# The aggregation over graph edges: windows written out one by one, and a loop over quads of windows

## The chip, the cores and the metric

One core of a Trainium2 chip runs the whole program in one launch. The metric is the device time of that launch in microseconds (us). Engines are named as the profile names them: PE is TensorE (PEld its weight loads), DVE is VectorE, ACT is ScalarE, POOL is GpSimd, SP is SyncE.

## The reference, cut to what matters

The reference is a network of eight blocks over 3125 nodes of 256 features and 53125 edges. The function that is changed computes a sum over the edges that end in a node. It is called three times: twice in the first block, once in the seventh.

```python
# _L0_gnn_ref, twice (W1a/W1b, then W2a/W2b)
def _gin_conv(x, src, dst, n, W1, b1, gamma, beta, W2, b2):
    agg = jax.ops.segment_sum(x[src], dst, num_segments=n)
    h = x + agg
...
# _L3_gnn_ref
    msg = t[etype, src]
    agg = jax.ops.segment_sum(msg, dst, num_segments=h.shape[0])
    return jax.nn.relu(agg + bias)
```

## The kernel before, in words

At the start the kernel sorts the edges by the node tile (128 nodes) of their destination. The sorted slots form `WT` = 440 **windows** of 128 edges, and each window belongs to one node tile. `m.lo1` holds each edge's destination within its tile, `m.src1` and `m.rel1` the row of the table to fetch for it, and `m.tn1` each window's tile number. A **quad** is `Q` = 4 windows.

`aggregate(nc, m, table, index)` does four things for every window w, each on its own engine and in its own queue:

- GpSimd (L631) gathers the window's 128 rows of 256 floats from `table` in HBM into one of 32 row buffers in `wide` (`m.BB`). From window 32 on it first waits until window w - 32 is summed.
- VectorE (L125, in `one_hot_rows`) makes one-hot matrices `S`, destination within the tile against edge, eight windows in one operation of 128x1024. It has room for 32 windows and works `LEAD` = 2 groups of eight ahead.
- TensorE (L643) multiplies `S` by the rows into one of eight PSUM banks. It waits for the one-hots, for the add of window w - 8, and for the gather.
- VectorE (L670) adds the bank to the node tile in `m.AGG`. The tile's number comes from a register: every eight windows `tile_registers` loads eight numbers from `m.tn1`, without a range check.

The counters `summed` (TensorE), `added` and `hot` (VectorE) and one `gathered` for each row buffer tie the engines together. All 440 windows are written out in the program, with constants in every wait and every address.

Other stages of the kernel have the same four steps in looped form: two of the graph attention (gathers L1452 and L1568, index copies L1427 and L1544) and one of the edge update (gathers L2186, adds L2260). They use `pipeline`, which writes `R` quads out in a loop body and shifts each step by its lead, and `NodeTiles`, which loads eight tile numbers every second quad with a range check of each (`node_tiles`). In them ScalarE copies the indices of a quad to a fixed place, `idx`, so that the gathers' addresses are constants inside the loop.

Of the kernel before, what the change touches and what calls it, by code (L numbers as in the profile page):

```python
# [16 lines left out]
ALU = mybir.AluOpType  # L17
# [4 lines left out]
I32 = mybir.dt.int32  # L22
# [3 lines left out]
P = 128  # L26
D = 256
KD = D // P
N = 3125
NT = -(-N // P)  # L30
# [5 lines left out]
Q = 4  # L36
WT = -(-((E + NT * (P - 1)) // P) // Q) * Q
# [18 lines left out]
class Chain:  # L56
# [8 lines left out]
    def step(self, ins):  # L65
        ins.then_inc(self.sem, 1)
        self.k += 1
        self.eng.wait_ge(self.sem, self.base + self.k)
# [31 lines left out]
def view(buf, off, *shape):  # L100

    n = 1
    for s in shape:
        n *= s
    v = buf[:, off:off + n]
    if len(shape) == 2:
        v = v.rearrange("p (a b) -> p a b", b=shape[1])
    if len(shape) == 3:
        v = v.rearrange("p (a b c) -> p a b c", b=shape[1], c=shape[2])
    return v  # L110


def tile_at(buf, t, a=0, b=D):

    return buf[:, bass.ds(t, 1), a:b].rearrange("p o d -> p (o d)")


def bcast(col, shape):
    return col.unsqueeze(len(col.shape)).to_broadcast(shape)


def one_hot_rows(v, m, S, rows):

    n = S.shape[1]
    return v.tensor_tensor(S, m.iota[:].unsqueeze(1).to_broadcast([P, n, P]), bcast(rows, [P, n, P]), ALU.is_equal)  # L125

# [16 lines left out]
def pipeline(eng, ring, *steps, total=QUADS):  # L143

    rounds = total // ring - 1

    def turn_of(q):
        for ahead, step in steps:
            if 0 <= q + ahead < total:
                step(q + ahead, (q + ahead) % ring, (q + ahead) // ring)  # L150

    assert all(0 <= ahead <= ring for ahead, _ in steps)
    for q in range(-max(ahead for ahead, _ in steps), 0):
        turn_of(q)
    with eng.Fori(0, rounds) as i:
        for u in range(ring):
            for ahead, step in steps:
                step(i * ring + (u + ahead), (u + ahead) % ring, i + (u + ahead) // ring)
    for q in range(rounds * ring, total):
        turn_of(q)  # L160
# [444 lines left out]
                                          m.PS[:, s, 0:D].rearrange("p (k n) -> p k n", k=KD)).then_inc(ps_used, 1)  # L605


def tile_registers(nc, eng, tn):

    return nc.values_load_multi_w_load_instructions(  # L610
        tn, engines=[eng.engine], min_val=0, max_val=NT - 1,
        skip_runtime_bounds_check_because="a count of node tiles started, less one: tile 0 starts at slot 0, and there are NT")[1]


def aggregate(nc, m, table, index):

    with Stage(nc) as st:
        hot, summed, added = (st.sem(s) for s in ("hot", "summed", "added"))
        R = 8
        RT = R * Q  # L620
        gathered = st.sems("gathered", RT)
        rows = view(m.BB, 0, RT, D)
        S = view(m.BB, RT * D, RT, P)
        block = st.block()

        @block.gpsimd
        def _(pool):
            for w in range(WT):
                if w >= RT:
                    pool.wait_ge(summed, w - RT + 1)  # L630
                nc.gpsimd.indirect_dma_start(rows[:, w % RT, :], None, table,  # L631
                                             bass.IndirectOffsetOnAxis(ap=index[:, w:w + 1], axis=0)
                                             ).then_inc(gathered[w % RT], 16)

        @block.tensor
        def _(pe):
            for w in range(WT):
                if w % (2 * Q) == 0:
                    pe.wait_ge(hot, w // (2 * Q) + 1)
                if w >= 2 * Q:  # L640
                    pe.wait_ge(added, w - 2 * Q + 1)
                pe.wait_ge(gathered[w % RT], w // RT * 16 + 16)
                nc.tensor.matmul(m.PS[:, w % (2 * Q), 0:D], S[:, w % RT, :], rows[:, w % RT, :], start=True, stop=True  # L643
                                 ).then_inc(summed, 1)

        @block.vector
        def _(dve):
            v = nc.vector
            EIGHT = 2 * Q
            LEAD = 2  # L650

            def hots(k):
                if k * EIGHT >= RT:
                    dve.wait_ge(summed, (k + 1) * EIGHT - RT)
                at = k * EIGHT % RT
                one_hot_rows(v, m, S[:, at:at + EIGHT, :], m.lo1[:, k * EIGHT:(k + 1) * EIGHT]).then_inc(hot, 1)

            for k in range(LEAD):
                hots(k)
            for k in range(WT // EIGHT):  # L660
                if k + LEAD < WT // EIGHT:
                    hots(k + LEAD)
                tiles = tile_registers(nc, dve, m.tn1[0:1, k * EIGHT:(k + 1) * EIGHT])
                for s in range(EIGHT):
                    w = k * EIGHT + s
                    dve.wait_ge(summed, w + 1)
                    if w:
                        dve.wait_ge(added, w)
                    at = tile_at(m.AGG, tiles[s])
                    v.tensor_tensor(at, at, m.PS[:, s, 0:D], ALU.add).then_inc(added, 1)  # L670


def store_table(nc, m, src, table, sums=None):
# [261 lines left out]
def gin(nc, m, a):  # L935
    zT = view(m.BB, 0, KD, NP)
    layernorm(nc, m, m.X, m.XN)
    turn(nc, m, m.XN, m.XT)
    batch_stats(nc, m, m.XT, a["L0_gnn_g0"], a["L0_gnn_b0"])
    normalise_nodes(nc, m, m.XT, m.XN)  # L940
    for conv, last in (("1", False), ("2", True)):
        store_table(nc, m, m.XN, m.table)
        aggregate(nc, m, m.table, m.src1)
        turn(nc, m, m.AGG, m.XT)
        linear_features(nc, m, m.XT, a[f"L0_gnn_W{conv}a"], a[f"L0_gnn_b{conv}a"], zT)
        batch_stats(nc, m, zT, a[f"L0_gnn_g{conv}"], a[f"L0_gnn_bt{conv}"])
        gin_output(nc, m, zT, a[f"L0_gnn_W{conv}b"], a[f"L0_gnn_b{conv}b"], last)
# [371 lines left out]
def graph_attention(nc, m, a):  # L1319
# [87 lines left out]
    with Stage(nc) as st:  # L1407
# [3 lines left out]
        gathered = st.sems("gathered", R * Q)  # L1411
        S = view(m.WS, 0, RS * Q, P)
        off = view(m.WS, RS * Q * P, RS * Q * P // 2).bitcast(BF16).rearrange("p (u e) -> p u e", e=P)
# [1187 lines left out]
def relations(nc, m, a):  # L2601
# [119 lines left out]
    with Stage(nc) as st:  # L2721
# [3 lines left out]
        def _(dve):  # L2725
            nc.vector.memset(m.AGG[:], 0.0)

    aggregate(nc, m, m.table_rel, m.rel1)
    with Stage(nc) as st:
        loaded, dstep = st.sem("loaded"), st.sem("dstep")  # L2730
# [262 lines left out]
```

## Time and profile before

| | us |
|---|---|
| median of 3 runs (7795.36 to 7812.67) | 7796.52 |
| the profiled execution's own time | 7795.36 |
| its span in the profile | 7793.7 |
| TensorE busy | 5231.8 |
| VectorE busy | 3546.0 |
| GpSimd busy | 3404.6 |
| ScalarE busy | 1486.0 |

The profile shows one execution. Times within it count from the start of its span. "L631" is line 631 of the kernel. In a row of the costliest groups the part behind the bar gives the busy time, the mean of one instruction in ns, and the idle time of the engine just before these instructions with what ended it. The profile infers the releaser of a wait; where it names an instruction that was done long before, as `residual<-in_x` in the middle of the program, the releaser was another.

### The profile page before, as it was taken

The numbers are of one execution on the slowest core, as the hardware profiler recorded it, in microseconds if no ns is written. First come the engines' busy times: TensorE is split into PE (matmuls) and PEld (weight loads), VectorE is DVE, ScalarE is ACT, GpSimd is POOL, SyncE is SP. The second block draws the span as 40 slices with busy tenths as digits, with TensorE's granted clock in tenths as the row PEclk, the third lists the DMA queues.
The fourth block names the chain that finished last, engine by engine and source line by source line (L and its number), as shares of the span: only waits on it lengthen the run. The fifth ranks groups of instructions, "written<-read, shape, count | busy, mean of one in ns | idle before, by whom it ended". The sixth has DMA issues, their size and how long they took to land. (4 is left out here: it accounts for less than half of the span.)

```text
span 7793.7 us, 88075 instructions
## 1 busy us (share of the span) xinstructions
PE 5231.8 (67%) x17714; PEld 3100.8 (40%) x17715; DVE 3546.0 (45%) x8494; ACT 1486.0 (19%) x3917; POOL 3404.6 (44%) x3528
## 2 busy tenths in 40 slices
PE   2265566566567577767775499499998476665545
PEld 0012223333334233345654487355555343332244
DVE  7387334334345466655665011455555422243412
ACT  0001000200032366721112122222323111000011
POOL 0711777367500266656660554255550110477422
PEclk9587666657688699977776799699999657766667
DMA  3101333233300000022330575233330032333235
GB/s 146 51 4 32 94 91 92 66 92 93 74 13 0 21 1 1 2 71 80 81 84 5 159 222 184 66 89 90 89 87 17 17 105 95 109 92 95 56 116 174
DMA packets 402784, 596.29 MB, mean 77 GB/s; under 512 B 130985, under 2 KB 305641, under 8 KB 401577
## 3 DMA queue, kind: packets, MB, share of 16 engines
q0 software_dynamic: 147584, 361.63, 16.8%
q1 hardware_dynamic: 255018, 232.69, 10.0%
q8 instruction: 59, 0.97, 0.1%
q14 instruction: 123, 1.01, 0.0%
HBM read 472.89 MB, written 121.17 MB: 76 GB/s over the span
## 5 line engine op out<-in xcount | busy, mean ns | idle before, releaser
L643 PE MATMUL ps<-wide 128*128 128x256 f32 x2640 | 1207.2, 578 | 745.1 <-issue 456.1
L631 POOL DMA_INDIRECT wide<-table,src x880 | 889.2, 1010 | 788.1 <-ACTq L94 429.1
L643 PEld LDWEIGHTS ps<-wide 128*128 128x128 f32 x2640 | 578.8, 262 | 1373.6 <-issue 840.5
L670 DVE TENSOR_TENSOR sums<-sums,ps 128x256 f32 x1320 | 554.9, 420 | 1188.3 <-PE ps L643 545.4
L631 POOL DMA_INDIRECT wide<-table_rel,rel x440 | 454.8, 1034 | 386.2 <-ACTq L94 218.4
L2186 POOL DMA_INDIRECT work<-table,work x440 | 450.4, 1024 | 367.6 <-PE ps L2223 223.0
L1568 POOL DMA_INDIRECT wide<-table_gat,work x440 | 467.6, 1063 | 293.7 <-ACT work L1544 152.8
L1452 POOL DMA_INDIRECT work<-table_max,work x440 | 434.0, 986 | 252.9 <-issue 137.5
L1471 PE MATMUL ps<-wide,work 128*128 128x512 f32 x880 | 492.3, 643 | 0.0
L1435 ACT ACTIVATE wide<-ident,work 128x128 f32<-128x128 f32 x1320 | 398.1, 387 | 6.2 <-DMA work<-table_max,work 3.9
L458 PE MATMUL ps<-wide 128*128 128x440 f16 x832 | 248.2, 387 | 217.6 <-issue 89.1
L1599 PE MATMUL ps<-wide,work 128*128 128x260 f32 x880 | 342.1, 545 | 76.8 <-DVE sums L1670 61.0
L593 PE MATMUL ps<-ident,work 128*128 128x128 f32 x650 | 112.8, 336 | 377.4 <-ACT work L582 374.6
L1500 DVE TENSOR_REDUCE work<-ps 128x16 f32<-128x2048 f32 x110 | 252.0, 2291 | 191.2 <-issue 142.4
L489 POOL DMA_INDIRECT rec<-sums,record x256 | 248.4, 970 | 198.3 <-DMA sums<-in_edge_attr 123.9
L2215 PE MATMUL ps<-work,wide 64*128 64x256 f32 x880 | 310.4, 433 | 0.0
L1469 PE MATMUL ps<-identb,work 128*128 128x512 bf16 x440 | 181.8, 413 | 187.8 <-ACT work L1438 171.5
L1670 DVE TENSOR_TENSOR sums<-sums,ps 128x260 f32 x440 | 186.6, 424 | 261.0 <-DMA work<-table_max,work 94.6
L2214 PE MATMUL ps<-wide 128*128 x880 | 300.7, 424 | 0.5 <-issue 0.4
L582 ACT COPY work<-sums 128x256 f32 x100 | 33.1, 402 | 1329.0 <-PEq L586 1328.5
L1745 POOL MEMSET work<- 128x400 f32 (+2 forms) x3 | 1.6, 517 | 642.4 <-ACTq L94 642.4
L1599 PEld LDWEIGHTS ps<-wide,work 128*128 128x128 f32 x880 | 216.1, 265 | 145.0 <-DVE sums L1670 76.4
(429 smaller groups left out, 9266.8 us busy)
## 6 DMA issues: line engine op xcount, KB each, us to landing
wide<-in_L_ffn_W SPq DMA_DIRECT2D x64, 1024.0 KB
wide<-in_L_ffn_expert_w SPq DMA_DIRECT2D x90, 256.0 KB
table_rel<-wide SPq DMA_DIRECT2D x20, 1024.0 KB
work<-rows_in SPq DMA_DIRECT2D x62, 256.0 KB
rows_out<-work SPq DMA_DIRECT2D x62, 256.0 KB
work<-rec SPq DMA_DIRECT2D x110, 136.0 KB
wide<-table,src POOLq DMA_INDIRECT x880
rec<-work POOLq DMA_DIRECT2D x6, 2176.0 KB
```

What stands on the lines that cost most here:

```text
L631: nc.gpsimd.indirect_dma_start(rows[:, w % RT, :], None, table, bass.IndirectOffsetOnAxis(ap=index[:, w:w + 1], axis=0)).then_inc(gathered ...
L643: nc.tensor.matmul(m.PS[:, w % (2 * Q), 0:D], S[:, w % RT, :], rows[:, w % RT, :], start=True, stop=True).then_inc(summed, 1)
L670: v.tensor_tensor(at, at, m.PS[:, s, 0:D], ALU.add).then_inc(added, 1)
L1435: nc.scalar.mul(diag[:, k * Q + s, h, :], m.ident[:], rows[:, u * Q + s, h:h + 1])
L1452: nc.gpsimd.indirect_dma_start(rows[:, q, :], None, m.table_max, bass.IndirectOffsetOnAxis(ap=idx[:, q:q + 1], axis=0)).then_inc(gathered[ ...
L1471: mm = nc.tensor.matmul(at, S[:, k * Q + s, :], diag[:, k * Q + s].rearrange("p h e -> p (h e)"), start=False, stop=True)
L1500: v.reduce_max(top[:, half * Q:(half + 1) * Q, :], m.PS[:, half * Q:(half + 1) * Q, :].rearrange("p s (h e) -> p s h e", h=H), AX).then_in ...
L1568: nc.gpsimd.indirect_dma_start(rows[:, q, :], None, m.table_gat, bass.IndirectOffsetOnAxis(ap=idx[:, q:q + 1], axis=0)).then_inc(gathered[ ...
L1599: te.matmul(m.PS[:, 4 + s, 0:RW], S[:, u * Q + s, :], rows[:, u * Q + s, :], start=True, stop=True).then_inc(summed, 1)
L2186: nc.gpsimd.indirect_dma_start(rows[:, k, 0:D], None, m.table, bass.IndirectOffsetOnAxis(ap=idx[:, u * Q + s:u * Q + s + 1], axis=0)).then ...
L2214: te.matmul(at, ST[:, k, :], tile_at(by_src, tiles[s]), start=True, stop=False)
L2215: mm = te.matmul(at, attT[0:EA, k, :], wa, start=False, stop=True)
```

## The change

`aggregate` takes the looped form of the other stages. A loop body covers 8 quads (`R` = 8) and is run 12 times through `pipeline`, and the last 14 quads are written out behind it. ScalarE gets a queue that copies the four index columns of a quad into `idx` in `m.WS`, once the quad eight back is summed. GpSimd waits for that copy once per quad and then starts four gathers. One-hots are made for a quad at a time (128x512), three quads ahead of the adds. The adds take their tile numbers from `NodeTiles`, with range checks. TensorE waits for the one-hots of each quad. `tile_registers` goes away. The row buffers (32), the PSUM banks (8) and the arithmetic stay.

```diff
-            for w in range(WT):
-                if w >= RT:
-                    pool.wait_ge(summed, w - RT + 1)
-                nc.gpsimd.indirect_dma_start(rows[:, w % RT, :], None, table,
-                                             bass.IndirectOffsetOnAxis(ap=index[:, w:w + 1], axis=0)
-                                             ).then_inc(gathered[w % RT], 16)
+            def indices(j, u, r):
+                act.wait_ge(summed, (j + 1) * Q)
+                nc.scalar.copy(idx[:, u * Q:(u + 1) * Q], index[:, bass.ds(j * Q, Q)]).then_inc(indexed, 1)
+            pipeline(act, R, (0, indices))
...
+            def gather(j, u, r):
+                pool.wait_ge(indexed, j + 1)
+                pool.sem_inc(issue, 1)
+                for q in range(u * Q, (u + 1) * Q):
+                    nc.gpsimd.indirect_dma_start(rows[:, q, :], None, table,
+                                                 bass.IndirectOffsetOnAxis(ap=idx[:, q:q + 1], axis=0)
+                                                 ).then_inc(gathered[q], 16)
+            pipeline(pool, R, (0, gather))
...
+            def sums(j, u, r):
+                pe.wait_ge(hot, j + 1)
+                for s in range(Q):
+                    q = u * Q + s
+                    pe.wait_ge(added, j * Q + s + 1)
+                    pe.wait_ge(gathered[q], r * 16 + 16)
+                    nc.tensor.matmul(m.PS[:, u % 2 * Q + s, 0:D], S[:, q, :], rows[:, q, :], start=True, stop=True
+                                     ).then_inc(summed, 1)
+            pe.sem_inc(summed, R * Q)
+            pipeline(pe, R, (0, sums))
...
-            def hots(k):
-                if k * EIGHT >= RT:
-                    dve.wait_ge(summed, (k + 1) * EIGHT - RT)
-                at = k * EIGHT % RT
-                one_hot_rows(v, m, S[:, at:at + EIGHT, :], m.lo1[:, k * EIGHT:(k + 1) * EIGHT]).then_inc(hot, 1)
...
+            def hots(j, u, r):
+                dve.wait_ge(summed, (j + 1) * Q)
+                one_hot_rows(v, m, S[:, u * Q:(u + 1) * Q, :], m.lo1[:, bass.ds(j * Q, Q)]).then_inc(hot, 1)
+            def add(j, u, r):
+                tiles = node_tile.of(j, u)
+                for s in range(Q):
+                    dve.wait_ge(summed, (j + R) * Q + s + 1)
+                    dve.wait_ge(added, 2 * Q + j * Q + s)
                     at = tile_at(m.AGG, tiles[s])
-                    v.tensor_tensor(at, at, m.PS[:, s, 0:D], ALU.add).then_inc(added, 1)
+                    v.tensor_tensor(at, at, m.PS[:, u % 2 * Q + s, 0:D], ALU.add).then_inc(added, 1)
+            dve.sem_inc(added, 2 * Q)
+            node_tile = NodeTiles(nc, dve, m.tn1)
+            pipeline(dve, R, (3, hots), (0, add))
```

## Rows read from the trace of the kernel before

**Rows 1.** The page's costliest groups: the changed function's matmuls, gathers and adds.

```profile
L643 PE MATMUL ps<-wide 128*128 128x256 f32 x2640 | 1207.2, 578 | 745.1 <-issue 456.1
L631 POOL DMA_INDIRECT wide<-table,src x880 | 889.2, 1010 | 788.1 <-ACTq L94 429.1
...
L670 DVE TENSOR_TENSOR sums<-sums,ps 128x256 f32 x1320 | 554.9, 420 | 1188.3 <-PE ps L643 545.4
L631 POOL DMA_INDIRECT wide<-table_rel,rel x440 | 454.8, 1034 | 386.2 <-ACTq L94 218.4
```

**Rows 2.** Line L631's instructions: shortest/median/longest ns, first and last start.

```profile
L631 POOL DMA_INDIRECT wide<-table_rel,rel x440: 951/957/1990, 6701.9 to 7323.6; - x147
```

**Rows 3.** Timeline of POOL in call one: start, us taken, engine, instruction [idle before].

```profile
1182.62 0.95 POOL L631 DMA_INDIRECT wide<-table,src  x1 [0.30 <-issue]
1183.88 1.80 POOL L631 DMA_INDIRECT wide<-table,src  x1 [0.30 <-issue]
```

**Rows 4.** Timeline of DVE in the same stretch.

```profile
1183.30 0.42 DVE L670 TENSOR_TENSOR sums<-sums,ps 128x256 f32 x1 [0.21 <-PE ps L643]
1183.63 1.22 DVE L125 TENSOR_TENSOR wide<-iota,lo 128x1024 f32<-128x1024 f32 x1
1184.77 0.41 DVE L670 TENSOR_TENSOR sums<-sums,ps 128x256 f32 x1
...
1189.53 1.22 DVE L125 TENSOR_TENSOR wide<-iota,lo 128x1024 f32<-128x1024 f32 x1
```

**Rows 5.** What POOL waited for before L631: us, times.

```profile
  PE ps L643: 158.3, 311
  DMA residual<-in_x: 49.1, 53
  DMA normed<-rows_out,back: 30.2, 21
```

**Rows 6.** Stretches, adds (L670) alone: length, busy (count), granted clock, DMA share, GB/s.

```profile
785.00:825.00 40.00, 3.35 (x8) 0.54 0.36 103
905.00:945.00 40.00, 19.76 (x47) 0.88 0.32 91
...
1105.00:1145.00 40.00, 3.37 (x8) 0.50 0.36 102
...
7238.00:7278.00 40.00, 20.75 (x50) 0.88 0.31 90
```

**Rows 7.** Looped gathers: two groups, one line's instructions, one line's waits (L1452).

```profile
L2186 POOL DMA_INDIRECT work<-table,work x440 | 450.4, 1024 | 367.6 <-PE ps L2223 223.0 <-issue 140.6 <-ACT work L2159 4.1
L1452 POOL DMA_INDIRECT work<-table_max,work x440 | 434.0, 986 | 252.9 <-issue 137.5 <-ACT work L1427 115.4
...
L1568 POOL DMA_INDIRECT wide<-table_gat,work x440: 952/957/6757, 3377.0 to 4091.5; - x147
...
  issue: 137.5, 386
```

**Rows 8.** Line L1544, the index copies of a looped stage.

```profile
L1544 ACT COPY work<-src x110: 176/193/198, 3376.0 to 4085.8; 128x4 int32 x96, 128x4 int32<-128x4 int32 x14
```

**Rows 9.** Line L125, one-hots of both sizes.

```profile
L125 DVE TENSOR_TENSOR work<-iota,lo x220: 676/684/721, 2652.3 to 4095.4; 128x512 f32<-128x512 f32 x110
...
L125 DVE TENSOR_TENSOR wide<-iota,lo x165: 1216/1218/1268, 746.9 to 7308.4; 128x1024 f32<-128x1024 f32 x165
```

**Rows 10.** Timeline of DVE in the edge update's looped stage.

```profile
5209.96 1.22 DVE L2251 TENSOR_TENSOR work<-work,ps 128x1024 f32<-128x1024 f32 x1 [2.96 <-PE ps L2215]
5213.22 0.42 DVE L2260 TENSOR_TENSOR sums<-sums,ps 128x257 f32 x1 [2.03 <-issue]
5213.80 1.56 DVE L2260 TENSOR_TENSOR sums<-sums,ps 128x257 f32 x3 [0.15 <-DVE sums L2260]
...
5217.39 1.22 DVE L2251 TENSOR_TENSOR work<-work,ps 128x1024 f32<-128x1024 f32 x1 [0.83 <-PE ps L2215]
5218.52 2.11 DVE L2260 TENSOR_TENSOR sums<-sums,ps 128x257 f32 x4
```

More of the change, by code:

```diff
@@ L605, in _ @@
                                           m.PS[:, s, 0:D].rearrange("p (k n) -> p k n", k=KD)).then_inc(ps_used, 1)
[L608 to L612, printed above, removed]
 def aggregate(nc, m, table, index):
     with Stage(nc) as st:
-        hot, summed, added = (st.sem(s) for s in ("hot", "summed", "added"))
+        indexed, hot, summed, added, issue = (st.sem(s) for s in ("indexed", "hot", "summed", "added", "issue"))
@@ L619, in aggregate, with _ @@
         R = 8
[L620 to L623, printed above, removed]
+        gathered = st.sems("gathered", R * Q)
+        rows = view(m.BB, 0, R * Q, D)
+        S = view(m.BB, R * Q * D, R * Q, P)
+        idx = view(m.WS, 0, R * Q).bitcast(I32)
         block = st.block()
+        @block.scalar
+        def _(act):
+            def indices(j, u, r):
+                act.wait_ge(summed, (j + 1) * Q)
+                nc.scalar.copy(idx[:, u * Q:(u + 1) * Q], index[:, bass.ds(j * Q, Q)]).then_inc(indexed, 1)
+            pipeline(act, R, (0, indices))
@@ L635, in _ @@
+            pipeline(pool, R, (0, gather))
         @block.tensor
         def _(pe):
[L637 to L644, printed above, removed]
+            def sums(j, u, r):
[6 more added lines that the diff above has]
+                                     ).then_inc(summed, 1)
@@ L648, in _ @@
             v = nc.vector
-            EIGHT = 2 * Q
-            LEAD = 2
-            def hots(k):
-                if k * EIGHT >= RT:
-                    dve.wait_ge(summed, (k + 1) * EIGHT - RT)
-                at = k * EIGHT % RT
-                one_hot_rows(v, m, S[:, at:at + EIGHT, :], m.lo1[:, k * EIGHT:(k + 1) * EIGHT]).then_inc(hot, 1)
[L658 to L668, printed above, removed]
+            def hots(j, u, r):
[6 more added lines that the diff above has]
+                    dve.wait_ge(added, 2 * Q + j * Q + s)
                     at = tile_at(m.AGG, tiles[s])
-                    v.tensor_tensor(at, at, m.PS[:, s, 0:D], ALU.add).then_inc(added, 1)
+                    v.tensor_tensor(at, at, m.PS[:, u % 2 * Q + s, 0:D], ALU.add).then_inc(added, 1)
+            dve.sem_inc(added, 2 * Q)
+            node_tile = NodeTiles(nc, dve, m.tn1)
+            pipeline(dve, R, (3, hots), (0, add))
 def store_table(nc, m, src, table, sums=None):
```

## The prediction

> **What bounds the kernel now.** The page's costliest groups come first, because the changed function owns three of them: its matmuls (L643), its gathers (L631, two calls on `table`, one on `table_rel`) and its adds (L670) [rows 1]. Each of the three calls handles 440 windows. The reader is to see that no engine is full: over the three calls GpSimd's gathers are busy 889.2 + 454.8 = 1344.0 us and VectorE's adds 554.9 us. The last call's gathers start from 6701.9 to 7323.6 us, 621.7 us or 1.413 us a window [rows 2]; the calls are alike, so some 1.87 ms of the program hang on the change.
>
> Next, GpSimd in order of time [rows 3]. A gather that nothing disturbs takes 0.96 us and the next starts 0.30 us later, 1.26 us a window. That floor is 440 x 1.26 = 555 us a call. Two things lie on top of it. The gathers' mean is above 0.957 us: 1344.0 - 1320 x 0.957 = 81 us over the three calls, and the rows show where: the gather at 1183.88 took 1.80 us while the one-hot operation of VectorE ran from 1183.63 [rows 3, 4]. And GpSimd waits for a free row buffer: 158.3 + 49.1 + 30.2 = 237.6 us before 385 gathers, whatever releaser the profile names [rows 5]; less the 0.30 us each of them has anyway (117 us), 121 us. Floor and surcharges give 1665 + 81 + 121 = 1867 us, which is three times 622. So GpSimd sets the pace, except where the 32 row buffers are full.
>
> Why they fill is in the table of stretches [rows 6]. VectorE completes 8 adds in 785 to 825 us and 8 in 1105 to 1145 us, against 32 that the gathers deliver in 40 us. In such a crawl the granted clock is 0.50 to 0.54, TensorE's lower level of 1.2 GHz for nearly all of it. Afterwards there are stretches of catching up, 47 adds in 40 us at 0.88. I marked ten of these (nine of 40 us and one of 20 us; the first and the last stand there): together 484 adds in 380 us, 0.785 us each. What starts a crawl the trace doesn't say.
>
> VectorE's own limit now: from one one-hot (1183.63) to the next (1189.53) eight adds fit in, 5.90 us, 0.74 us a window [rows 4]. The catching up runs close to that limit.
>
> **The change part by part.**
>
> GpSimd. 440 written-out gathers become a loop of 8 quads. The looped gathers of L1452 have the same form, and their idle time put down to issue is 137.5 us before 386 gathers, 0.356 us against 0.304 us [rows 7]: at most 386 x 0.052 = 20 us a call for loop and waits, and nothing if those are one-off. I take 5 us a call. The Trainium skill, page "Runtime: NRT & Kernel Launch", section "Instruction fetch mechanics", says that a taken branch out of the fetched pages stops the engine for a fetch, which speaks against a loop. With 12 branches a call the 20 us above would be 1.7 us each at most; by that rule the sum would be up to 3 x 15 = 45 us higher.
>
> ScalarE is idle in these calls and now copies four index columns per quad, 110 copies of 0.193 us [rows 8]. The copy stands alone on its queue. It waits until the quad eight back is summed completely, where a single gather waited for its own buffer, so the ring holds 28 to 32 windows instead of 32. While buffers are free this costs nothing; at each of some twelve fillings up to 4 x 1.26 = 5 us are lost. I take 2 us each, 24 us; bounds 0 and 60.
>
> One-hots. 55 operations of 1.218 us a call become 110 of 0.684 us [rows 9], 67 to 75 us of VectorE. What they do to the gathers matters more. Looped neighbours with 0.684 us one-hots have mean gathers of 0.986 us (L1452) and 1.024 us (L2186) [rows 7], 13 and 29 us a call above 0.957 us, against 27 us now. Those stages run other VectorE work too. I take 19 us: 8 us less a call, 24 us in all; bounds +6 and -42. The Trainium skill, page "SBUF — State Buffer", section "Who interferes with whom", says that a VectorE operation with two SBUF inputs contends with a GpSimd instruction that reads SBUF, exclusively and to its end. The 1.80 us gather agrees, and by it shorter operations give shorter stretchings.
>
> Adds. The looped adds of L2260 have exactly the new form, `NodeTiles` with its range checks included. Where the tiles are in registers, the first add starts 1.13 us after the start of the preceding 1.22 us operation (5217.39 to 5218.52); where eight tile numbers are read and checked, it starts 3.26 us after (5209.96 to 5213.22) [rows 10]. Within a quad adds start 0.57 us apart. With the 0.684 us one-hot ahead of them in place of 1.22 us I put the two turns at 0.6 and 3.26 us, since the reading is work of the sequencer and goes on under a short operation as under a long one. Eight windows are then 3.26 + 0.6 + 2 x (3 x 0.57 + 0.34) = 7.96 us, 0.34 us being from the last add to the one-hot as now (1183.30 to 1183.63) [rows 4]: 1.00 us a window.
>
> That is under GpSimd's 1.26 us, so in steady flow it is hidden by the gathers, and eight PSUM banks cover a pause of 3.3 us. It isn't hidden in catching up: 0.785 us become 1.00 us. In the ten stretches 380 us then do 380 adds instead of 484. A hundred windows more stay in the ring, and the next crawl fills it that much sooner. Each is 1.26 us of waiting GpSimd: 104 x 1.26 = 131 us at most. Some of it is worked off later at the difference of 1.26 and 1.00 us, before the next crawl; I take 60%, 79 us. Bounds: 0, if crawls don't fall behind catching up, and 131.
>
> TensorE has the same matmuls; its `hot` wait now counts quads, three ahead of the adds, as much as two groups of eight nearly were. `sem_inc(issue)` and two more semaphores to clear are below 1 us a call.
>
> Sum: loop 15 + ring 24 - stretched gathers 24 + slower catching up 79 = +94 us; I shade the ring and catching up by 15 us, since both count the same full ring. +79 us on the profiled execution's 7795.4 us is 7874 us, and its median lies 1.2 us higher: **7875 us**.
>
> **The rivals.**
>
> *Only GpSimd's pace counts (faster).* If the full ring costs as much as before, only the stretched gathers change, up to -42 us: 7755 us. It decides if the catching up needs no more than 1.26 us a window. For it: GpSimd is behind a full ring in only 121 of 1867 us. Against: that is just what 484 adds in 380 us bought. Within this case is the stronger form, that VectorE's steadier pace keeps TensorE from crawling: all 121 us back, 7650 us.
>
> *The changes cancel.* Loop and ring near nothing, catching up 20 to 40 us against 24 to 42 saved: 7780 to 7820 us. For it: everything added stands on engines with idle time.
>
> *It becomes like its looped neighbour (much slower).* The gathers of L1568, same loop and same ring, start from 3377.0 to 4091.5 us, 714.5 us [rows 7], 93 us more than a call now. Three times that: 8075 us. For it: pauses of 3.3 us on VectorE and waits of a whole quad make TensorE idle more often, and crawls may grow with that. Against: VectorE there has the weighting and exponents as well. Intermediate lengths, two crawls more a call at about 20 us, give 7990 us.
>
> *The loop's branch stalls*, and nothing else costs: all of the 20 us a call worked out above, 60 us, 7856 us, inside my range; I give it no chance of its own beside the forecast, which it would not be told apart from by time.
>
> **How the numbers follow.** The forecast case, slower by 0.4 to 1.7% (7825 to 7930 us), has 0.54; much slower 0.18; cancel 0.12; GpSimd's pace and no crawls 0.16. A run can tell 0.3% (23 us) from no change. So faster 0.16, same 0.12, slower 0.72. The range 7765 to 8010 us leaves out the far ends of both outer cases, about 2 in 10 together.
>
> **What would show it.** Right: adds per 40 us of catching up fall from about 50 to about 40; the eight-window cycle of adds is near 8 us; gathers take about 1.00 us in the mean; GpSimd's idle time before them, now partly put down to the index copy, grows by some 80 us over the three calls; crawls stay about as many. Wrong: catching up as quick as now, or crawls of another number or length. That last is what the trace explains least, and it is the likeliest cause of a miss.

## The result: 3.4% slower, and where the time went

| | before | after |
|---|---|---|
| median of 4 runs each, us | 7804.6 (7795.4 to 7819.5) | 8075.9 (8060.1 to 8090.9) |
| ratio after / before, 95% interval | | 1.0343 (1.0318 to 1.0368) |
| span of the profiled execution, us | 7793.7 | 8153.9 |

The direction was forecast, the size was not: +271 us instead of +79 us, above the range of 7765 to 8010 us. The span of the profiled execution of after lies 1% above the median of its timed runs, so its rows are read for where the time is, not for its total.

First the costliest groups of the page, which answer to [rows 1]. Of the changed function's lines matmuls are now L647, gathers L633, index copies L623 and adds L667.

```profile
L647 PE MATMUL ps<-wide 128*128 128x256 f32 x2640 | 1031.3, 544 | 1233.9 <-DVE sums L667 686.7
L633 POOL DMA_INDIRECT wide<-table,work x880 | 859.7, 977 | 1011.3 <-ACT work L623 743.8
L667 DVE TENSOR_TENSOR sums<-sums,ps 128x256 f32 x1320 | 554.5, 420 | 1460.7 <-issue 1238.4
L633 POOL DMA_INDIRECT wide<-table_rel,work x440 | 428.7, 974 | 512.5 <-ACT work L623 383.2
```

The adds take what they took, 420 ns. The gathers became cheaper: 859.7 + 428.7 = 1288.4 us instead of 1344.0. Yet GpSimd's idle time ahead of them went from 788.1 + 386.2 to 1011.3 + 512.5 us, 350 us more. Both sums hold the wait ahead of the first gather of each call, 647.6 us before and 672.7 us after; without it the rise is some 325 us. What TensorE mostly waits for is now VectorE's adds (686.7 us), and what VectorE waits for ahead of an add is "issue": nothing that another engine does. The next two fences show that figure alone, of before (L670) and of after (L667), total us and number of waits.

```profile
  issue: 142.1, 159
```

```profile
  issue: 1238.4, 302
```

Next the gathers' first and last start, and what GpSimd waited for ahead of them, which answer to [rows 2, 5].

```profile
L633 POOL DMA_INDIRECT wide<-table_rel,work x440: 951/957/1374, 6951.7 to 7672.7; - x147
...
  ACT work L623: 1126.9, 113
```

The last call's gathers now extend over 721.0 us instead of 621.7. The 1126.9 us hold the 672.7 us ahead of the three first gathers. So GpSimd waits for a full ring for some 454 us over the three calls, in 110 waits, instead of the 237.6 us of [rows 5]. It no longer sets the pace; VectorE does. The stretches of adds alone, cut as those of [rows 6] are, show it too:

```profile
785.00:825.00 40.00, 6.31 (x15) 0.51 0.29 85
...
905.00:945.00 40.00, 8.81 (x21) 0.73 0.29 85
...
1105.00:1145.00 40.00, 11.09 (x27) 0.67 0.23 66
```

The eights and the 47 of before are both gone. Crawls aren't rarer; they are so frequent that each 40 us holds one or two, and none is all catching up. Other stretches of 40 us in the three calls hold 15 to 31 adds.

One of them, closely. First VectorE's timeline; ahead of every second quad of adds VectorE reads and checks eight tile numbers.

```profile
975.97 2.11 DVE L667 TENSOR_TENSOR sums<-sums,ps 128x256 f32 x4 [13.71 <-issue]
978.00 0.68 DVE L125 TENSOR_TENSOR wide<-iota,lo 128x512 f32<-128x512 f32 x1
978.60 2.10 DVE L667 TENSOR_TENSOR sums<-sums,ps 128x256 f32 x4
980.62 0.68 DVE L125 TENSOR_TENSOR wide<-iota,lo 128x512 f32<-128x512 f32 x1
983.67 2.11 DVE L667 TENSOR_TENSOR sums<-sums,ps 128x256 f32 x4 [2.37 <-issue]
...
988.32 0.69 DVE L125 TENSOR_TENSOR wide<-iota,lo 128x512 f32<-128x512 f32 x1
1004.14 2.11 DVE L667 TENSOR_TENSOR sums<-sums,ps 128x256 f32 x4 [15.14 <-issue]
```

Then GpSimd's timeline over the same stretch: a run of 16 gathers, 0.30 us apart, and a wait on either side.

```profile
981.31 0.95 POOL L633 DMA_INDIRECT wide<-table,work  x1 [8.14 <-ACT work L623]
982.57 0.96 POOL L633 DMA_INDIRECT wide<-table,work  x1 [0.30 <-issue]
...
1000.22 0.96 POOL L633 DMA_INDIRECT wide<-table,work  x1 [0.30 <-issue]
1009.57 1.03 POOL L633 DMA_INDIRECT wide<-table,work  x1 [8.40 <-ACT work L623]
```

One reading ends before the adds of 983.67 and leaves 2.37 us idle; the next, the same instructions, leaves 15.14 us (to 1004.14), and it starts some 7 us into the run of gathers (981.31 to 1001.18). Their own rows, shortest/median/longest ns: the register operations and the range asserts of line L165 in the short reading (window 980 to 985 us), then in the long one (989 to 1003 us).

```profile
L165 DVEq FUSED_REGOPS  x8: 183/183/190, 981.1 to 983.1; - x8
L165 DVEq SEQ_ASSERT  x8: 23/23/23, 981.4 to 983.3; - x8
```

```profile
L165 DVEq FUSED_REGOPS  x8: 15/495/705, 988.8 to 1001.9; - x8
L165 DVEq SEQ_ASSERT  x8: 2/694/1403, 989.9 to 1002.6; - x8
```

The median assert goes from 23 to 694 ns. So VectorE's adds aren't slow, and nothing that the profile shows makes them wait: its small instructions are slow. They are still slow after the last gather has ended on GpSimd (1001.18 us): the last assert starts at 1002.6 us. Sixteen windows take 1004.14 - 975.97 = 28.2 us, 1.76 us each; 12.8 us of it (15.14 - 2.37) is what the long reading takes more than the short one. From the first gather to the start of the last add the three calls take 753.6, 734.7 and 750.2 us, 1.70 us a window in the mean.

The trace of the kernel before had held both prices, in its looped stages. The asserts of line L165 in the graph attention (window 2650 to 3300 us), then in the edge update (5100 to 5900 us), from which [rows 10] took the price:

```profile
L165 DVEq SEQ_ASSERT  x400: 2/23/714, 2657.7 to 3297.8; - x134
L165 DVEq SEQ_ASSERT  x416: 23/23/33, 5107.0 to 5865.6; - x139
```

In the edge update 104 of GpSimd's 109 runs of gathers are four long, and no assert takes over 33 ns. In the graph attention the longest run has 32 gathers, and asserts take up to 714 ns.

### The profile page after: what moved, and what is told of

Same layout as the page of the kernel before. It is cut to its first block and busy times, and to the rows that moved or that the text cites. A ratio compares the mean times of both kernels' runs of the same rounds, so it can differ in the third digit from the quotient of the medians.

```text
span 8153.9 us, 95902 instructions
## 1 busy us (share of the span) xinstructions
PE 5071.9 (62%) x17714; PEld 3157.0 (39%) x17715; DVE 3562.2 (44%) x8659; ACT 1547.2 (19%) x4247; POOL 3350.7 (41%) x3528
## 5 line engine op out<-in xcount | busy, mean ns | idle before, releaser
L647 PE MATMUL ps<-wide 128*128 128x256 f32 x2640 | 1031.3, 544 | 1233.9 <-DVE sums L667 686.7
L633 POOL DMA_INDIRECT wide<-table,work x880 | 859.7, 977 | 1011.3 <-ACT work L623 743.8
L647 PEld LDWEIGHTS ps<-wide 128*128 128x128 f32 x2640 | 630.9, 265 | 1634.8 <-issue 836.2
L667 DVE TENSOR_TENSOR sums<-sums,ps 128x256 f32 x1320 | 554.5, 420 | 1460.7 <-issue 1238.4
L633 POOL DMA_INDIRECT wide<-table_rel,work x440 | 428.7, 974 | 512.5 <-ACT work L623 383.2
L623 ACT COPY work<-src 128x4 int32 (+1 forms) x220 | 42.2, 193 | 1391.8 <-PE ps L647 979.0
```

Of the source, the lines that this page charges most:

```text
L633: nc.gpsimd.indirect_dma_start(rows[:, q, :], None, table, bass.IndirectOffsetOnAxis(ap=idx[:, q:q + 1], axis=0)).then_inc(gathered[q], 16)
L647: nc.tensor.matmul(m.PS[:, u % 2 * Q + s, 0:D], S[:, q, :], rows[:, q, :], start=True, stop=True).then_inc(summed, 1)
L667: v.tensor_tensor(at, at, m.PS[:, u % 2 * Q + s, 0:D], ALU.add).then_inc(added, 1)
```

## The experiments

Ratios are to the kernel before, run on the same chip in the same set. Its median differed from set to set (7856.2, 7876.8, 7871.4 us, and 7803.5 us in the one run of the last), so microseconds of different sets aren't subtracted. Within the first set alone its runs lie between 7782.9 and 7880.4 us, 1.2% apart; the intervals allow for that. "Idle put down to issue" is that of VectorE ahead of the adds, three calls.

### The parts one by one

The new kernel without the range checks; everything else of the change stays.

```diff
+class UncheckedTiles(NodeTiles):
+    def of(self, j, u):
+        if u % 2 == 0:
+            self.tiles = tile_registers(self.nc, self.eng, self.tn[0:1, bass.ds(j * Q, 2 * Q)])
+        return self.tiles[u % 2 * Q:(u % 2 + 1) * Q]
...
-            node_tile = NodeTiles(nc, dve, m.tn1)
+            node_tile = UncheckedTiles(nc, dve, m.tn1)
```

> The changed kernel, with the range checks of the tile numbers left out in the aggregation alone (the values are the same, so the result is too). Three theories of the 270 us that the change costs. Theory I, VectorE's instruction stream: in a crawl each register instruction of VectorE takes some 0.70 us instead of 0.02 to 0.19 us, and the change adds some 16 to 24 such instructions per eight windows, nearly all of them range checks. Then most of the loss goes with them: 7850 to 7930 us. Theory II, the coarser ring: a quad's gathers wait for ScalarE's copy, which waits for a whole quad's sums. Then nothing changes: 8050 to 8090 us. Theory III, the loop itself (waits and addresses worked out in registers on every engine): also little change, 8000 to 8090 us.

The kernel before with the range checks, and nothing else of the change.

```diff
-                tiles = tile_registers(nc, dve, m.tn1[0:1, k * EIGHT:(k + 1) * EIGHT])
+                tiles = node_tiles(nc, dve, m.tn1[0:1, k * EIGHT:(k + 1) * EIGHT])
```

> The kernel before, written out, with range checks of the tile numbers added and nothing else. Theory I (VectorE's instruction stream): 7970 to 8080 us, most of the 270 us, with short crawls of some 12 us that begin among the checks. Theories II (coarser ring) and III (loop): the checks cost 8 x 0.28 = 2.2 us per eight windows, hidden under 10 us of gathers: 7800 to 7830 us.

The kernel before with ScalarE's copies of the indices, one wait of GpSimd per quad, and so the ring of quads.

```diff
+                act.wait_ge(summed, (j + 1 - R) * Q)
+                nc.scalar.copy(idx[:, j % R * Q:(j % R + 1) * Q], index[:, j * Q:(j + 1) * Q]).then_inc(indexed, 1)
...
-                if w >= RT:
-                    pool.wait_ge(summed, w - RT + 1)
+                if w % Q == 0:
+                    pool.wait_ge(indexed, w // Q + 1)
...
-                                             bass.IndirectOffsetOnAxis(ap=index[:, w:w + 1], axis=0)
+                                             bass.IndirectOffsetOnAxis(ap=idx[:, w % RT:w % RT + 1], axis=0)
```

> The kernel before, written out, with the index copies on ScalarE and one wait of GpSimd per quad, and nothing else of the change. Theory II (coarser ring): 7900 to 8070 us. Theories I and III: 7800 to 7830 us; my prediction's own term for it was 24 us.

The kernel before with one-hots of 128x512 per quad, three quads ahead.

```diff
-                one_hot_rows(v, m, S[:, at:at + EIGHT, :], m.lo1[:, k * EIGHT:(k + 1) * EIGHT]).then_inc(hot, 1)
+                one_hot_rows(v, m, S[:, at:at + Q, :], m.lo1[:, j * Q:(j + 1) * Q]).then_inc(hot, 1)
...
```

> The kernel before, written out, with one-hots made for four windows at a time, three quads ahead of the adds, and nothing else of the change. My prediction's term: gathers are stretched less, 24 us faster (7770 to 7790 us). Theory I: 55 more instructions of VectorE a call with their waits, so 0 to 30 us slower where they fall into crawls: 7800 to 7830 us.

| kernel | median us | ratio (95%) | idle put down to issue, us |
|---|---|---|---|
| all but the checks | 7894.9 | 1.0084 (1.0050 to 1.0118) | 526.6 |
| checks alone | 7931.7 | 1.0129 (1.0082 to 1.0176) | 862.4 |
| copies and ring of quads alone | 7848.3 | 1.0005 (0.9967 to 1.0043) | 197.0 |
| quad one-hots alone | 7856.1 | 1.0016 (0.9981 to 1.0050) | 121.8 |
| the whole change | 8075.9 | 1.0343 (1.0318 to 1.0368) | 1238.4 |

The checks are the larger cause, and they interact: alone 1.3%, the rest alone 0.8%, together 3.4%. Taking the checks out of the new kernel gives back 1.0343 / 1.0084, about 2.6% or 200 us; the two ratios are of different sets. Ring and one-hots cost nothing that these intervals show. The checks alone cost less than either expectation for them: 1.3% is some 100 us, where one theory had at least 170 us on 7800 us and the other at most 30 us. The row of the adds' group in the kernel with the checks alone:

```profile
L670 DVE TENSOR_TENSOR sums<-sums,ps 128x256 f32 x1320 | 556.4, 422 | 1293.2 <-issue 862.4 <-PE ps L643 228.6 <-DVE sums L670 107.5
```

### The checks doubled

The new kernel, each pair of quads' tile numbers read and checked twice.

```diff
             def add(j, u, r):
                 tiles = node_tile.of(j, u)
+                if u % 2 == 0:
+                    tiles = node_tile.of(j, u)
```

> The changed kernel, with the load and the range checks of the eight tile numbers done twice. Theory I (VectorE's instructions, slow in a crawl): 17 more register instructions and asserts per eight windows, as much again as the checks added, so at least 130 us more than the changed kernel, a ratio of 1.05 or more to the kernel before. If VectorE were limited only outside crawls, 2.9 us more per eight windows would make 1.36 us a window, 100 us below what a call takes now: no change, a ratio of 1.034.

8511.4 us, ratio 1.0831 (1.0767 to 1.0894), idle put down to issue 1591.5 us. The second reading costs 1.0831 - 1.0343, 4.9% or some 380 us: 165 more readings at 2.3 us each. That is the price of an undisturbed one (2.37 us idle), and all of it counts, since VectorE sets the pace. It isn't the 7.5 us of a mean one, and the trace shows why: from the load of the numbers to the last assert, 156 of the 165 second readings take under 4 us. Of the first readings 94 of 165 do, as many as in the new kernel.

### GpSimd's pace: pauses after 8, 16 and 32 gathers

If unbroken runs of gathers make the small instructions slow, breaking the runs must make them quick. GpSimd waits, after every eighth gather, until that gather has landed; in the new kernel and in the kernel before:

```diff
+                if u in (2, 4, 6):
+                    pool.wait_ge(gathered[u * Q - 1], r * 16 + 16)
...
+                if u == 7:
+                    pool.wait_ge(gathered[R * Q - 1], r * 16 + 16)
```

> The changed kernel with the same pause of GpSimd after every eight gathers. Theory I-a (runs of gathers slow the feed of VectorE's instructions): the crawls, now one in every 28 us, shrink, and the kernel gets faster than the changed one by 50 to 200 us, a ratio of 1.01 to 1.03 to the kernel before. Theory I-b (no connection): no faster than the changed kernel, a ratio of 1.034 or more.

```diff
+                if w and w % (2 * Q) == 0:
+                    pool.wait_ge(gathered[(w - 1) % RT], (w - 1) // RT * 16 + 16)
```

> The kernel before, with one more wait of GpSimd: after every eight gathers it lets the last of them land (some 2.5 us after its start) before it starts the next. In the traces so far VectorE's slow instructions lie in unbroken runs of gathers and end about 1 us after a run has ended. Theory I-a: an unbroken run slows the feed of VectorE's instructions, and a pause lets it recover. Then the crawls shrink or vanish, and the full ring with them: up to 121 us come back, against 55 pauses of 1.2 to 1.5 us a call (some 220 us in all where GpSimd sets the pace): 7850 to 7960 us by the kernel before's 7850, with no crawl of 40 us left. Theory I-b: the crawls have nothing to do with the runs; then the pauses come on top: 8000 to 8070 us, crawls as before.

The new kernel: 8078.9 us, 1.0252 (1.0190 to 1.0314). The kernel before: 8071.5 us, 1.0270 (1.0202 to 1.0339). Two kernels that were 3.4% apart can't be told apart any more. Line L165 over the first call of the new kernel with pauses, 440 asserts:

```profile
L165 DVEq FUSED_REGOPS  x464: 57/183/206, 749.8 to 1455.3; - x155
L165 DVEq SEQ_ASSERT  x440: 23/23/39, 751.0 to 1455.5; - x147
```

The same rows over the first call of the new kernel without them:

```profile
L165 DVEq FUSED_REGOPS  x464: 2/183/1422, 746.9 to 1496.4; - x155
L165 DVEq SEQ_ASSERT  x440: 2/23/1403, 748.2 to 1496.6; - x147
```

With pauses no assert takes over 39 ns and no register operation over 206 ns; without, up to 1403 and 1422 ns. Not one is slow any more. Yet against the new kernel without pauses (1.0343, in another set) only some 0.9% comes back, and the kernel before becomes slower, to about the time expected if its crawls had stayed. For a second price shows up: two stretches of the adds (L671) in the kernel with pauses.

```profile
785.00:825.00 40.00, 10.29 (x25) 0.54 0.28 81
825.00:865.00 40.00, 10.35 (x25) 0.50 0.27 80
```

25 adds in 40 us, 1.6 us a window, now by GpSimd: eight gathers at 1.26 us and a landing. TensorE waits for the gathers (397.8 us put down to their DMA in the two calls on `table`), and in the second stretch it stands at a granted clock of 0.50, the lower level of 1.2 GHz.

Longer runs between pauses, to find where the slowness begins: after 16 in the new kernel, after 16 in the one without checks, after 32 in the kernel before. The edits differ from those above in their counts alone.

> The changed kernel with a pause of GpSimd after every 16 gathers instead of eight. In the run with a pause after eight no slow instruction of VectorE was left in the aggregation, and the gathers took 711 us a call, 2.4 to 2.65 us a pause above their floor. If the pause after 16 still prevents crawls: 577 + 27 x 2.6 = 647 us of gathers a call, a ratio of 1.005 to 1.01. If crawls begin again, since they began 8 to 10 us into a run and 16 gathers take 20 us: a ratio of 1.025 to 1.035, as with the changed kernel.

> The loop without range checks, and with a pause of GpSimd after every 16 gathers. With a third fewer instructions of VectorE the feed should last through 16 gathers: no crawls, 647 us of gathers a call, a ratio of 1.005, against 1.0084 of the loop without checks or pauses. If a crawl needs no shortage of instructions: as the loop without checks with pauses on top, 1.015 to 1.03.

> The kernel before with a pause of GpSimd after every 32 gathers (after eight it was 2.7% slower, with no crawl left). In the kernel before crawls began 20 to 60 us into a run. If 32 gathers (40 us) are short enough: 577 + 13 x 2.65 = 612 us of gathers a call, 10 us less than now, a ratio of 0.996. If crawls still begin: 1.00 to 1.01.

| kernel | median us | ratio (95%) |
|---|---|---|
| new, pause after 16 | 8142.2 | 1.0377 (1.0318 to 1.0437) |
| new without checks, pause after 16 | 7891.5 | 1.0028 (0.9996 to 1.0060) |
| before, pause after 32 | 7885.1 | 1.0007 (0.9965 to 1.0050) |

A pause after 16 doesn't help the new kernel, whose full ring already cuts its runs at 16 (61 of its 93 runs). In the one without checks it may win back part of the 0.8%; the two intervals barely overlap (1.0050 to 1.0118 without pauses, in another set). The time came as expected there, the reason didn't: register operations of up to 1410 ns are left in its trace, so its crawls haven't gone. In the kernel before with pauses after 32, 35 to 39 adds in a call still come over 4 us after the one ahead. None of these beats the kernel before.

### Is it the gathers, their bytes, their rows, or something else in the loop?

Every second gather left out; an odd window multiplies the rows of the window ahead of it, so its sums are of other rows.

```diff
-                for q in range(u * Q, (u + 1) * Q):
+                for q in range(u * Q, (u + 1) * Q, 2):
...
-                    pe.wait_ge(gathered[q], r * 16 + 16)
-                    nc.tensor.matmul(m.PS[:, u % 2 * Q + s, 0:D], S[:, q, :], rows[:, q, :], start=True, stop=True
+                    if s % 2 == 0:
+                        pe.wait_ge(gathered[q], r * 16 + 16)
+                    nc.tensor.matmul(m.PS[:, u % 2 * Q + s, 0:D], S[:, q, :], rows[:, q - s % 2, :], start=True, stop=True
```

> The changed kernel with every second gather left out: the windows of odd number multiply the rows of the window before them, so the sums are others. TensorE and VectorE have the same instructions but for half of TensorE's waits for gathers. Theory I-a: with GpSimd pausing, VectorE doesn't crawl, and a call takes what VectorE needs, 1.00 us a window or 440 us, instead of some 745 us: 7200 to 7300 us. Theory I-b (the crawls come from VectorE's code or the loop alone): crawls of the same kind every 28 us, above 7900 us.

7286.8 us (one run). Its adds:

```profile
L668 DVE TENSOR_TENSOR sums<-sums,ps 128x256 f32 x1320 | 554.4, 420 | 618.4 <-issue 417.2 <-PE ps L648 29.4 <-DVE sums L668 20.6
```

The same 165 readings leave 417.2 / 165 = 2.5 us each, against 1238.4 / 165 = 7.5 us. From the first gather to the start of the last add the calls take 458.9, 452.9 and 454.0 us, 1.03 us a window: about what VectorE needs when it is left alone. A few slow instructions remain (asserts of up to 723 ns in the first call).

Gathers of 64 of the 256 columns (a quarter of the bytes, 192 columns of each row stay zero):

```diff
-                    nc.gpsimd.indirect_dma_start(rows[:, q, :], None, table,
+                    nc.gpsimd.indirect_dma_start(rows[:, q, 0:64], None, table.rearrange("t (a c) -> (t a) c", c=64),
```

> The changed kernel, with gathers of 64 of the 256 columns (rows of a quarter of the length, from another view of the table, into buffers cleared once; the sums are others). The number of gathers, of rows and of descriptors stays, the bytes fall to a quarter. If VectorE's crawl comes from the bytes that the gathers move, it goes: a call takes 1.26 to 1.3 us a window (570 us instead of 745), 7500 to 7600 us. If it comes from what GpSimd or the queues do for each gather, whatever its size, the crawls stay: 1.65 to 1.71 us a window, 8040 to 8100 us.

Gathers of 64 of the 128 rows of a window (half the rows; the other half stays zero):

```diff
-                    nc.gpsimd.indirect_dma_start(rows[:, q, :], None, table,
-                                                 bass.IndirectOffsetOnAxis(ap=idx[:, q:q + 1], axis=0)
+                    nc.gpsimd.indirect_dma_start(rows[0:64, q, :], None, table,
+                                                 bass.IndirectOffsetOnAxis(ap=idx[0:64, q:q + 1], axis=0)
```

> The changed kernel, with 64 of the 128 rows gathered in each of the 440 gathers (the other rows stay zero; the sums are others). If the crawl goes with the descriptors, that is the rows: it goes or gets much shorter, and a call takes what GpSimd or VectorE needs, at most 1.26 us a window, 7400 to 7600 us. If it goes with the gathers as instructions one behind the other: 1.6 to 1.7 us a window, above 8000 us.

8172.8 and 8108.0 us (one run each): as slow as the new kernel. Both clear the row buffers on VectorE at the start of each call, before GpSimd may gather, and their times hold that. The first lies above the 8040 to 8100 us expected if the crawls stay. Two rows of the one with half the rows, its gathers' group and what its adds waited for:

```profile
L634 POOL DMA_INDIRECT wide<-table,work x880 | 830.1, 943 | 1033.5 <-issue 604.5 <-ACT work L624 295.6 <-DVE wide L671 133.3
...
L669 DVE TENSOR_TENSOR sums<-sums,ps 128x256 f32 x1320 | 554.6, 420 | 1415.3 <-issue 1125.7 <-PE ps L649 83.9 <-remote 45.3
```

Neither bytes nor rows matter much; a gather of half the rows keeps GpSimd busy for 943 ns instead of 977, and 1125.7 us put down to issue stay. Last, the same loop, buffers and waits with all bytes moved, but by plain copies of 128 consecutive rows that SyncE issues; GpSimd does nothing in the calls, and the sums are of other rows.

```diff
-                    nc.gpsimd.indirect_dma_start(rows[:, q, :], None, table,
-                                                 bass.IndirectOffsetOnAxis(ap=idx[:, q:q + 1], axis=0)
-                                                 ).then_inc(gathered[q], 16)
+                    t = q % NT
+                    sp.dma_start(rows[:, q, :], table[t * P:(t + 1) * P, :]).then_inc(gathered[q], 16)
```

> The changed kernel, with the gathers replaced by plain copies of 128 rows (one node tile after the other, instead of the indexed rows; the sums are others), started by SyncE in the same loop with the same waits. 128 KB a window still arrive in the same row buffers and signal the same semaphores. If the crawl comes from GpSimd's issuing of gathers: no slow instruction of VectorE, 1.03 us a window as with half of the gathers, 7270 to 7330 us. If it comes from the arrival of data and signals for VectorE's neighbours: crawls as before, 1.6 to 1.7 us a window, above 8000 us.

7177.2 us (one run). Its adds over three calls; line L165 from 730 to 1300 us, which is the first call and some of the second; and a stretch of the adds alone. First the adds:

```profile
L666 DVE TENSOR_TENSOR sums<-sums,ps 128x256 f32 x1320 | 554.3, 420 | 559.7 <-issue 390.2 <-PE ps L646 30.9 <-DVE sums L666 19.1
```

Line L165:

```profile
L165 DVEq FUSED_REGOPS  x507: 57/183/210, 730.9 to 1299.5; - x169
L165 DVEq SEQ_ASSERT  x480: 23/23/39, 732.2 to 1299.7; - x160
```

The stretch of adds:

```profile
825.00:865.00 40.00, 16.84 (x41) 0.88 0.44 133
```

All checks are there, the DMA engines move more per microsecond than in the stretches of either kernel (133 GB/s against at most 103), and nothing is slow: 41 windows in 40 us at a clock of 0.88. The time came out below the 7270 to 7330 us expected. So what slows VectorE's small instructions is GpSimd's gathers one after another, and not traffic, the checks or the loop by themselves. This last run changes two things at once, who issues the transfers and the queue they go through, so whether it is GpSimd's issuing or the gathers' transfers in its queue isn't shown. For the latter speaks that in the crawl above the slowness outlasts the last gather on GpSimd.

## Why the prediction missed, step by step

**Who sets the pace before.** Right in the rows: 1.26 us a gather as the floor, ring full at times. But that the floor bounds the time is in doubt, by the run with quad one-hots alone: its gathers' busy time is 1291.6 us, 52 us less, and it isn't faster (1.0016, 0.9981 to 1.0050). Its GpSimd waits 331.8 us for the ring instead of 237.6. What a crawl is was left open ("What starts a crawl the trace doesn't say"). With pauses of GpSimd the kernel before loses its crawls as well: of adds over 4 us apart there were 24 to 41 in a call, and 5 or 6 are left. So crawls belong to unbroken runs of gathers there too. That they are VectorE's small instructions was read in the new kernel's rows, and isn't shown for the kernel before: in its two crawls of [rows 6] the adds' own register operations take 57 ns, as anywhere, and 4.9 or 5.6 us pass between many of its adds. The row is that of 785 to 825 us.

```profile
L670 DVEq FUSED_REGOPS  x8: 57/57/57, 786.7 to 824.5; - x8
```

**The loop on GpSimd, +15 us.** Too small as a price of the whole loop, but not through its branch. Everything but the checks costs 0.84%, some 66 us (39 to 93), where loop, ring and stretched gathers had come to 15 + 24 - 24 = 15 us. The trace of the kernel without checks bounds the branch. On GpSimd the gap ahead of the first gather of a round is 0.30 us in 28 of 36 cases, as between any two gathers. On VectorE the adds on both sides of a turn are 1.69 us apart, against 1.17 us within a round, so 36 turns cost 19 us at most. The page "Runtime: NRT & Kernel Launch" of the Trainium skill, section "Instruction fetch mechanics", has a taken branch out of the fetched pages stop the engine for a fetch; these gaps leave no more than 0.5 us for one. The larger part of the 66 us is probably again VectorE's own instructions, now waits and addresses from registers: its idle time put down to issue rose from 142.1 to 526.6 us, and they too become slow, as in this row of line L680, a wait.

```profile
L680 DVEq ALU_OP  x1116: 1/40/1411, 743.0 to 7377.5; - x186
```

**The ring of quads, +24 us.** 1.0005 (0.9967 to 1.0043) alone: nothing measurable, 24 us (0.3%) not excluded. The full ring does cost GpSimd time in the new kernel, but as an effect: GpSimd waits for a late VectorE.

**Gathers less stretched, -24 us.** Right for the gathers, wrong for the time. Their busy time fell by 56 us, to 25 us above 1320 x 0.957, and by 52 us with quad one-hots alone, so the shorter one-hots are the cause. This agrees with the page "SBUF — State Buffer" of the Trainium skill, section "Who interferes with whom", as the prediction used it. It bought nothing in either kernel: GpSimd waited longer for the ring instead.

**Slower catching up, +79 us.** The step that failed: that reading and checking eight tile numbers always takes 3.26 us from the start of the operation ahead to the first add, so that eight windows are 7.96 us and "in steady flow it is hidden by the gathers". That cycle is there: 975.97 to 983.67, 7.70 us for eight windows with a short reading, in which the adds start 3.05 us after the one-hot (980.62 to 983.67); and the 1.00 us a window is what the kernel with half the gathers runs at (1.03). But the price came from the edge update [rows 10], whose gathers come four at a time and whose readings are all short, and it was taken for all readings. Beside 16 gathers in a row it is 15.8 us (988.32 to 1004.14), and the mean idle time per reading is 7.5 us instead of 2.4. With this VectorE needs 1.70 us a window, above GpSimd's 1.26 us: the checks aren't hidden in steady flow, and not only catching up suffers. The term measured about 200 us, not 79.

**The shading by 15 us** and "crawls stay about as many" went the same way: crawls became shorter (some 12 us) and came about every 30 us (24 or 25 in a call of some 750 us). The prediction had named crawls of another number or length as the likeliest cause of a miss, and priced more of them only beside a rival (7990 us), not in its sum.

**The rivals.** The fast one fell, though its condition held: catching up between two slow readings takes 7.70 / 8 = 0.96 us a window, under 1.26. With the slow readings in it VectorE's mean is 1.70. The one that sets the call beside the looped neighbour gave 8075 us and 8075.9 came. That number is luck: in the neighbour's stage (gathers L1568) all readings but one take under 4 us, so its 714.5 us don't come from slow checks. Its mechanism holds in half: the calls lost more to crawls, but not from waits of a whole quad (1.0005 alone); they lost it to register work that becomes slow beside GpSimd's gathers. Of the signs foreseen, 40 adds in 40 us never came (15 to 31 did), and GpSimd's idle time within the calls rose by some 325 us, not 80.

## What to carry to other kernels

Count an engine's register, assert and wait instructions per tile as work, and take their price from a stretch with the same neighbours at work: here the same eight checks left 2.4 or 15 us idle, by whether GpSimd was in a long run of gathers. Look at the longest of such instructions in the trace that is at hand, not only at one stretch or the median: 714 ns stood there beside 23. Idle time put down to "issue" on the engine that others wait for is the view that shows it; a sum over busy times doesn't. And where a trace has stalls that it doesn't explain, first ask which added instructions would fall into them, before costing those at the quiet price.

## What the runs showed of the hardware

- While GpSimd issues indirect gathers back to back (1.26 us each), small instructions of VectorE's sequencer go from 23 or 183 ns to about 700 ns. In the new kernel it begins mostly 7 to 11 us into a run and mostly goes on for 1 to 3 us after the last gather has ended on GpSimd. A pause after every eighth gather (until it lands) removes it altogether in these calls; after every sixteenth it doesn't. Half the rows or a quarter of the columns change little; plain copies by SyncE at 133 GB/s don't cause it. By what path the gathers get in the way isn't shown.
- The pause has its own price: 1.6 us a window, with TensorE at its lower clock level, so it makes neither kernel as fast as the one before (1.0252 and 1.0270). No version here that computes the same sums beats the kernel before by more than can be measured.
- Shorter one-hots (128x512 for 128x1024) make the gathers beside them cheaper, 979 and 977 ns in the mean instead of 1010 and 1034, and the kernel no faster (1.0016).
- Checks and loop together cost more than the sum of each alone (3.4% against 1.3% + 0.8%).
